# Two mixture-of-experts stages: 48 units become 43, with another way of routing the rows to them

**Profiler page.** How to read it: one execution, slowest core, us unless ns; L and a number is a source line. 1 busy time by engine, 2 the same in 40 slices (tenths; PEclk the granted TensorE clock), 3 DMA queues, 4 the chain that set the end, 5 groups by cost and what they waited for, 6 DMA issues and landing times.

```text
span 4209.6 us, 55366 instructions; the slowest of 8 cores (4147.6 to 4209.6 us)
## 1 busy us (share of the span) xinstructions
PE 3322.2 (79%) x19904; PEld 1558.4 (37%) x19904; DVE 1171.8 (28%) x2008; ACT 1313.0 (31%) x1825; POOL 1055.3 (25%) x1136
## 2 busy tenths in 40 slices
PE   4878966196997989989999355599984459899992
PEld 2322213043443544535445144333321224455541
DVE  4546654100000000000000567655553501110004
ACT  4545554121222221222221112455562312122210
POOL 2000000423223332333323365100000233333223
PEclk9999988597998999999999655899997779999996
DMA  6997063579999999999999778999999447787767
GB/s 121 197 116 95 11 86 95 142 157 205 196 187 199 202 200 202 192 208 204 206 199 192 222 235 245 120 111 109 110 110 118 102 175 270 245 276 252 221 202 254
DMA packets 244644, 735.76 MB, mean 175 GB/s; under 512 B 60432, under 2 KB 77072, under 8 KB 236192
## 3 DMA queue, kind: packets, MB, share of 16 engines
q0 software_dynamic: 177296, 592.73, 73.9%
q1 hardware_dynamic: 67088, 139.48, 10.4%
HBM read 933.09 MB, written 206.05 MB: 271 GB/s over the span
## 4 chain that ended last, share of the span: by engine, by line
PE 63%; DMA 16%; issue 8%; DVE 7%; another core or an unknown queue 2%; ACT 2%; POOL 1%; DVEq 0%; SPq 0%; ACTq 0%; POOLq 0%
PE psA L728 6%; PE psy L728 6%; PE psA L708 6%; PE psB L708 6%; PE psy L708 5%; PE psB L728 5%; PE ptb L708 5%; PE ptb L728 5%; PE ptb L306 5%; PE psy L363 4%; DMA cpowers<-sb_AR 4%; DMA sb_AR<-w1t,sb_widx 3%; PE ptb L301 3%; PE psy L367 2%; DMA sb_AR<-w2cast,sb_widx 2%
## 5 line engine op out<-in xcount | busy, mean ns | idle before, releaser
L728 PE MATMUL psy<-sb_AR 128*128 128x512 bf16 x1344 | 390.4, 388 | 37.0 <-DMA sb_AR<-w2t,sb_widx 28.0
L728 PE MATMUL psA<-sb_AR 128*128 128x512 bf16 x1344 | 392.5, 389 | 33.8 <-DMA sb_AR<-w2t,sb_widx 25.1
L380 ACT ACTIVATE sb_AR<-psA 128x1024 bf16<-128x1024 f32 x320 | 301.0, 941 | 172.2 <-PE psA L334 171.5
L627 POOL DMA_INDIRECT sb_AR<-w1t,sb_widx x240 | 225.0, 938 | 503.1 <-PE psB L728 123.6
L627 POOL DMA_INDIRECT sb_AR<-w2cast,sb_widx x240 | 228.7, 953 | 459.9 <-PE psA L708 104.8
L380 ACT ACTIVATE sb_AR<-psB 128x1024 bf16<-128x1024 f32 (+1 forms) x320 | 273.8, 856 | 220.3 <-PE psB L334 218.6
L306 PE MATMUL ptb<-sb_AR 128*128 128x512 bf16 x1024 | 310.3, 400 | 40.0 <-DMA sb_AR<-cattn 16.6
L363 PE MATMUL psy<-sb_AR 128*64 128x512 bf16 (+3 forms) x1280 | 245.5, 378 | 91.4 <-DVE sb_sq L420 59.1
L708 PE MATMUL psA<-sb_AR 128*128 128x512 bf16 (+3 forms) x1536 | 293.4, 345 | 29.2 <-ACT sb_AR L667 18.3
L708 PE MATMUL psB<-sb_AR 128*128 128x512 bf16 (+3 forms) x1536 | 288.3, 341 | 11.1 <-ACT sb_AR L755 5.3
L728 PE MATMUL ptb<-sb_AR 128*128 128x512 bf16 x960 | 293.3, 379 | 0.0
(11 more groups left out here) (231 smaller groups left out, 4100.9 us busy)
## 6 DMA issues: line engine op xcount, KB each, us to landing
yrows<-sb_AR SPq DMA_DIRECT2D x36, 1024.0 KB
w2cast<-w2t POOLq DMA_DIRECT2D x32, 1024.0 KB, 38.7
w1cast<-w POOLq DMA_DIRECT2D x32, 1024.0 KB, 38.6
w2cast<-w POOLq DMA_DIRECT2D x32, 1024.0 KB, 38.1
sb_AR<-xgroup SPq DMA_DIRECT2D x18, 1024.0 KB
xgroup<-sb_AR SPq DMA_DIRECT2D x24, 512.0 KB, 21.5
sb_x<-x SPq DMA_DIRECT2D x4, 2048.0 KB, 23.9
xspill<-sb_x SPq DMA_DIRECT2D x4, 2048.0 KB, 21.5
```

What stands on the lines that cost most here:

```text
L380: e.activation(sb3(u["probsT"][:, p0:p0 + 1024], 2)[:, :, c0:512], sb3(u["sps"][i % 2], 2)[:, :, c0:512], AF.Exp, scale=0.125).then_inc(s[ ...
L627: e.indirect_dma_start(ring[:, (c % RING) * 2048:(c % RING) * 2048 + 2048], None, src, bass.IndirectOffsetOnAxis(widx[:, col:col + 1], 0)) ...
L728: mm = e.matmul(yb[t], h[:, fs * 512 + t * 128:fs * 512 + t * 128 + 128], ring[:, w0:w0 + 512], start=(fs == 0), stop=(fs == nfs - 1))
```

**Old kernel.**

| what | value |
|---|---|
| measured, median of 3 | 4209.7 us (4200.02 to 4213.8) |
| profiled execution | 4211.16 us, its span 4209.6 us (core 1) |
| busy share of the span | TensorE 79%, VectorE 28%, ScalarE 31%, GpSimd 25% |
| DMA | mean 175 GB/s; software queue 73.9%, hardware queue 10.4% |
| the chain that ended last | TensorE 63%, DMA 16%, issue 8%, VectorE 7% |
| layer 0: first output matmul; first expert matmul | at 659.83 us; at 850.39 us |
| layer 0's expert stage, 1000 to 2200 us | software queue 93.2%, hardware queue 7.9% of the 16 engines |
| layer 1: first output matmul; first expert matmul | at 3232.81 us; at 3414.70 us |
| layer 1's expert stage, 3500 to 4100 us | DMA 65 to 84% busy, TensorE 89 to 100% |

**Task.**

```
x = x + attention0(layernorm(x))        # 16 heads of 64, causal, projections 1024x1024
x = x + experts0(layernorm(x))          # 8 experts, top 2, 1024 -> 4096 -> 1024, gelu, biases
x = x + long_convolution(layernorm(x))  # 16 states, kernels from powers of q = 1 - sigmoid*sigmoid
h = layernorm(x, w1); h = h + attention1(layernorm(h, ln1_w))
x = x + (h + experts1(layernorm(h, ln2_w)))   # 8 experts, top 2, 1024 -> 2048 -> 1024, gelu
# experts: logits = x @ router; the two largest; weights softmax of the two;
#          y = sum over the two of weight * (gelu(x @ w1[e] + b1[e]) @ w2[e] + b2[e])
```

**Modification.** The slots become eight of 4 units, four of 2 and three of 1 (43 units), each given in turn to the expert with most units left. `xgroup` becomes a region of 2048 rows for each expert (17408 rows with a spare part), so a row's place there needs only its rank within its expert: routing is split in four blocks of four tiles, done beside the output stage, and the rows are written block by block. Rows are fetched per unit by indirect loads on GpSimd's queue. Zeroing covers the larger `xgroup` from a 128x256 tile of zeros. In layer 0, 12 of 16 pieces of each second matrix are cast (before 8), all ahead of the load of the output projection; in layer 1, 6 of 8 (before 8). Two casts run at a time, before four.

```diff
-SIZES = (4,) * 9 + (3, 3, 2, 2, 1, 1)
-ORDER = (0, 13, 1, 2, 14, 3, 11, 4, 5, 12, 6, 9, 7, 8, 10)
+SIZES = (4,) * 8 + (2,) * 4 + (1,) * 3
+ORDER = (0, 12, 1, 8, 2, 3, 13, 4, 9, 5, 10, 6, 14, 7, 11)
+XROWS = 8 * 2048 + 1024
+ZD = XROWS // 1024
-CW2 = 8
+CW2 = 12
+CW2_1 = 6
 def cast(e, g, dst, dst0, src, src0, piece):
-    if piece >= 4:
-        e.wait_ge(g["ct%d" % (piece % 4)], 16 * (piece // 4))
+    if piece >= 2:
+        e.wait_ge(g["ct%d" % (piece % 2)], 16 * (piece // 2))
...
 # out_tensor, in the loop over tiles (out_scalar and out_vector call mo_logits, mo_choose, mo_place)
+            if k >= 4 and k % 4 == 0:
+                mo_rank(e, m, u, k // 4 - 1)
...
 # mo_gpsimd
-    mo_scatter(e, s, u, xg, 0)
-    e.wait_ge(*s("ix", 4))
+    e.wait_ge(*s("ix", 5))
...
-        if c == 4:
-            mo_scatter(e, s, u, xg, 1)
+        if c == 2:
+            e.wait_ge(*s("sc", 512))
+            mo_rows(e, s, u, xg, 0)
+        if c == 6:
+            mo_rows(e, s, u, xg, 1)
+        if k == 2 and 1 <= slot < NS - 1:
+            e.wait_ge(*s("xp", TILES0[slot]))
+            mo_rows(e, s, u, xg, slot + 1)
...
+def mo_rows(e, s, u, xg, k):
+    for t in range(SLOTS[k]):
+        r0, col = (k % 2) * 4096 + t * 1024, 272 + ORDER[k] * 4 + t
+        e.indirect_dma_start(u["xrow"][:, r0:r0 + 1024], None, xg,
+                             bass.IndirectOffsetOnAxis(u["widx"][:, col:col + 1], 0)
+                             ).then_inc(s["xr%d" % (k % 2)], 16)
+def mo_scatter(e, s, u, xg, xg_ready=None):
     for t in range(NT):
+        if t % 4 == 0:
+            e.wait_ge(*s("sp", t // 2 + 2))
+        for k in range(2):
+            e.indirect_dma_start(xg, bass.IndirectOffsetOnAxis(
+                u["spos"][:, k * 16 + t:k * 16 + t + 1], 0),
+                u["lnt"][:, t * DM:(t + 1) * DM], None).then_inc(s["sc"], 16)
...
 # cv_power (VectorE, between attention steps)
     if g == 0:
-        e.wait_ge(*ring_free)
-        e.wait_ge(*s("kz", 48))
         e.memset(sb3(wr, 16)[:, :, 0:1], 1.0).then_inc(s["wm"], 1)
...
 # sync
-            for k in range(ROWS // 256):
-                e.dma_start(xg[k * 256:k * 256 + 256, :].rearrange("(p r) c -> p (r c)", p=128),
-                            AR[:, 65536:67584]).then_inc(g["zg"], 16)
+            for k in range(ZD):
+                e.dma_start(xg[k * 1024:k * 1024 + 1024, :].rearrange("(p r) (h c) -> p (r h) c",
+                                                                      p=128, h=4),
+                            zero.rearrange("p (r c) -> p r c", r=1).to_broadcast([128, 32, 256])
+                            ).then_inc(g["zg"], 16)
...
 # gpsimd, layer 0
-            cast_w2(e, g, w2b, w2d0, 0, 4 * CW2 - 8)
+            cast_w2(e, g, w2b, w2d0, CW2, 16, 0, 0, 4 * CW2)
             e.wait_ge(*a0("fu", FIRST[NG]))
             e.dma_start(sb3(at["wo"], 8), cmaj(od, 0, DM, 0, DM)).then_inc(a0["wo"], 16)
-            cast_w2(e, g, w2b, w2d0, 4 * CW2 - 8, 4 * CW2)
             cv_table_gpsimd(e, c0, cv, cp)
-            mo_gpsimd(e, m0, mo, 16, w1d0, w2d0, b1d, b2d, xg, w2_ready=cast_done(g, 4 * CW2),
-                      xg_ready=g("zg", 16 * (ROWS // 256)), w2_some=w2b)
+            mo_scatter(e, m0, mo, xg, xg_ready=g("zg", 16 * ZD))
+            e.wait_ge(*c0("kt", 16))
+            mo_gpsimd(e, m0, mo, 16, w1d0, w2d0, b1d, b2d, xg, w2b, CW2,
+                      w2_ready=cast_done(g, 4 * CW2))
 # gpsimd, layer 1
-            cast_1(e, g, w1b1, w1d1, 0, 8, 32)
-            cast_1(e, g, w2b1, w2d1, 32, 0, 24)
+            cast_w1(e, g, w1b1, w1d1, 4 * CW2, 8, 32)
+            cast_w2(e, g, w2b1, w2d1, CW2_1, 8, 4 * CW2 + 32, 0, 16)
...
             e.dma_start(sb3(at["wo"], 8), cmaj(cpd, 0, DM, 0, DM)).then_inc(a1["wo"], 16)
-            cast_1(e, g, w2b1, w2d1, 32, 24, 32)
+            cast_w2(e, g, w2b1, w2d1, CW2_1, 8, 4 * CW2 + 32, 16, 4 * CW2_1)
```

More of the change, by code:

```diff
@@ L461, in out_tensor @@
             e.wait_ge(*ln("tp_ev", k + 1))
+            if k >= 4 and k % 4 == 0:
+                e.wait_ge(*m("lg", k // 4))
+            if k >= 5 and k % 4 == 1:
+                e.wait_ge(*m("rk", k // 4))
             for ct in range(NC):
@@ L504, in out_vector @@
             ln_weigh(e, ln, raw, wrow, u["lnt2"], tt - 2)
-SIZES = (4,) * 9 + (3, 3, 2, 2, 1, 1)
-ORDER = (0, 13, 1, 2, 14, 3, 11, 4, 5, 12, 6, 9, 7, 8, 10)
+        if tt >= 8 and tt % 4 == 0:
+            mo_choose(e, m, u, tt // 4 - 2)
+        if tt >= 9 and tt % 4 == 1:
+            mo_place(e, m, u, tt // 4 - 2)
+    mo_choose(e, m, u, 3)
+    mo_place(e, m, u, 3)
+SIZES = (4,) * 8 + (2,) * 4 + (1,) * 3
+ORDER = (0, 12, 1, 8, 2, 3, 13, 4, 9, 5, 10, 6, 14, 7, 11)
 SLOTS = tuple(SIZES[k] for k in ORDER)
 NS = len(SLOTS)
-ROWS = sum(SIZES) * 128
+UNITS_ALL = sum(SIZES)
+ROWS = UNITS_ALL * 128
 ROW0 = [sum(SIZES[:k]) * 128 for k in ORDER]
 TILES0 = [sum(SLOTS[:k]) for k in range(NS + 1)]
+PARITY0 = [sum(SLOTS[k % 2:k:2]) for k in range(NS + 2)]
+XROWS = 8 * 2048 + 1024
+ZD = XROWS // 1024
 RING = 12
-MO_SEMS = ("rt_w rt lg rc sig a rank pos ix b10 b11 sc xr0 xr1 xp xe h h_ev wc y y_ev ys0 ys1 b20 b21"
-           " cb sa" + "".join(" w%d" % k for k in range(RING))
+MO_SEMS = ("rt_w rt lg rc sig a rank rk cnt sp ru pos ix b10 b11 sc xr0 xr1 xp xe h h_ev wc y y_ev ys0"
+           " ys1 b20 b21 cb sa" + "".join(" w%d" % k for k in range(RING))
            + "".join(" gt%d" % k for k in range(12)))
-K_WT, K_ID, K_PAIR, K_PIECE, K_SLOT, K_ROW, K_P, K_ONE, K_OWN, K_LATER = (
-    0, 8, 16, 20, 28, 44, 60, 61, 72, 80)
+(K_WT, K_ID, K_UNIT, K_TIE, K_REGION, K_PLACE, K_Z, K_FIRST, K_ROW, K_P, K_ONE, K_OWN, K_LATER) = (
+    0, 8, 16, 32, 40, 48, 64, 80, 96, 112, 113, 121, 129)
+K_COLS = 145
 def route_consts():
-    k = np.zeros((128, 96), dtype=np.float32)
+    k = np.zeros((128, K_COLS), dtype=np.float32)
     p = np.arange(128, dtype=np.float32)
@@ L534, in route_consts @@
     k[:, K_ID:K_ID + 8] = np.arange(8)
-    k[:, K_PAIR:K_PAIR + 4] = 384.0 + 512.0 * np.arange(4)
-    k[:, K_PIECE:K_PIECE + 3] = 128.0 * np.arange(3)
-    k[:, K_SLOT:K_SLOT + NS] = np.arange(NS)
+    k[:, K_UNIT:K_UNIT + 16] = 128.0 * np.arange(16)
+    k[:, K_TIE:K_TIE + 8] = (np.arange(8) - 8.0) / 64.0
+    k[:, K_REGION:K_REGION + 8] = 2048.0 * np.arange(8)
+    k[:, K_PLACE:K_PLACE + NS] = [128.0 * sum(SIZES[:j]) for j in range(NS)]
+    k[:, K_Z:K_Z + NS] = 128.0 * np.array(SIZES)
+    k[:, K_FIRST:K_FIRST + NS] = np.arange(NS) > 0
     k[:, K_ROW:K_ROW + 16] = 128.0 * np.arange(16) + p[:, None]
@@ L555, in mo_chunk_done, with cast_w2, cast_w1, mo_gpsimd @@
     return s("wc", slot * (nw - 2) + dh * (nw // 2 - 1) + q + 1)
-CW2 = 8
+CW2 = 12
+CW2_1 = 6
 def cast(e, g, dst, dst0, src, src0, piece):
-    if piece >= 4:
-        e.wait_ge(g["ct%d" % (piece % 4)], 16 * (piece // 4))
+    if piece >= 2:
+        e.wait_ge(g["ct%d" % (piece % 2)], 16 * (piece // 2))
     e.dma_start(dst[dst0:dst0 + 256, :],
-                src[src0:src0 + 256, :]).then_inc(g["ct%d" % (piece % 4)], 16)
-def cast_w2(e, g, dst, src, first, last):
+                src[src0:src0 + 256, :]).then_inc(g["ct%d" % (piece % 2)], 16)
+def cast_w2(e, g, dst, src, chunks, of, piece0, first, last):
     for i in range(first, last):
-        x, k = i // (CW2 // 2), i % (CW2 // 2)
-        cast(e, g, dst, i * 256, src, x * 2048 + k * 256, i)
-def cast_1(e, g, dst, src, piece0, first, last):
+        x, k = i // (chunks // 2), i % (chunks // 2)
+        cast(e, g, dst, i * 256, src, x * of * 128 + k * 256, piece0 + i)
+def cast_w1(e, g, dst, src, piece0, first, last):
     for i in range(first, last):
-        cast(e, g, dst, i * 256, src, i * 256, 4 * CW2 + piece0 + i)
+        cast(e, g, dst, i * 256, src, i * 256, piece0 + i)
 def cast_done(g, pieces):
-    return [(g["ct%d" % k], 4 * pieces) for k in range(4)]
-def mo_gpsimd(e, s, u, nw, w1, w2, b1, b2, xg, w1_ready=(), w2_ready=(), xg_ready=None,
-              w2_some=None):
+    return [(g["ct%d" % k], 8 * pieces) for k in range(2)]
+def mo_gpsimd(e, s, u, nw, w1, w2, b1, b2, xg, w2_some, some, w1_ready=(), w2_ready=()):
     pos, widx, ring = u["pos"], u["widx"], u["ring"]
-    if xg_ready is not None:
-        e.wait_ge(*xg_ready)
-    e.wait_ge(*s("pos", 2))
-    mo_scatter(e, s, u, xg, 0)
-    e.wait_ge(*s("ix", 4))
+    e.wait_ge(*s("ix", 5))
     for c in range(NS * 2 * nw):
         slot, k = c // (2 * nw), c % (2 * nw)
-        if c == 4:
-            mo_scatter(e, s, u, xg, 1)
+        if c == 2:
[6 more added lines that the diff above has]
+            mo_rows(e, s, u, xg, slot + 1)
         if c >= RING:
@@ L623, in mo_gpsimd @@
         src = w1 if k < nw else w2
-        if w2_some is not None and nw <= k < nw + CW2:
-            col = 272 + ORDER[slot] * CW2 + k - nw
+        if nw <= k < nw + some:
+            col = 332 + ORDER[slot] * some + k - nw
             src = w2_some
@@ L640, in mo_gather @@
     if first == 0:
+        e.wait_ge(*s("pos", 2))
         e.wait_ge(*s("ys0", 16 * NS))
```

(163 more changed lines are left out.)

170 lines of the change are left out of this document (67 added, 103 removed).

**Outcome.** Change in run time: +4.2%.

The changed kernel takes 4377.49 us (median of 4, 4364.36 to 4422.5) against 4210.73 us for the kernel before in the same runs: ratio 1.042, 95% interval 1.0338 to 1.0501. It is slower.

What follows compares the result with a forecast made beforehand. Bounds: software-queue transfers during both attentions, the routing gap, and the expert stages (layer 0 held by DMA, layer 1 by TensorE). 4210 less 277 of gains plus 125 of delay gave 4058 us; predicted 4055, range 3960 to 4200.

Steps and rivals of the forecast that it cites:

- the cost of the longer zeroing and casting in layer 0's attention: Layer 0's attention: more casts and zeroing, with power stores queued behind it, start the output stage 125 us later.
- its strongest way to the other side: Layer 0's attention: power stores stuck behind zeroing, some 400 us stall, about 4330 us; all slower outcomes together 0.15.
- 23 MB more at 297 GB/s, doubled for short runs: Layer 0's attention: zeroing grows from 12.6 to 35.7 MB in 512-byte runs, 78 us more, likely twice that.
- 48 casts in place of 24: Layer 0's attention: 24 more weight pieces cast at 9 us each, 216 us more.
- the some 150 us before 560 us: Layer 0's attention: idle time of some 150 us before 560 us, read from the rate row.
- Five units fewer and more bf16 weights in layer 0: Layer 0's expert stage, held by DMA: 60 weight pieces become bf16 and fewer rows move, gaining 95 us.
- The full 138 us of TensorE time: Layer 0's expert stage: five units fewer at 27.6 us each save 138 us of TensorE, but DMA holds the stage.
- Five units fewer in layer 1: Layer 1's expert stage, held by TensorE: at 13.8 us a unit, a gain of about 62 us.
- Fewer casts ahead of layer 1's projection weights: Layer 1: eight pieces fewer ahead of the projection weights remove most of a 55.5 us wait, gaining 50 us.
- Routing beside the output stage: Routing gaps shrink, less the routing steps moved into the VectorE-paced output stages: gains of 25 and 45 us.

Runs made afterwards that it cites:

- zeroing last: The changed kernel with its 17 zeroing transfers issued behind the power stores and their reads in SyncE's program: 4039.73 us, ratio 0.9501 to the kernel before.
- four variants: The changed kernel with zeroing last (4039.73 us), casts after the zeroing (4108.24 to 4366.54 us), 4096-byte zeroing runs (4330.66 us), or four casts in flight (4401.81 us).

**Why the prediction was wrong.**

The prediction was faster, 4055 us in a range of 3960 to 4200; measured was 4377.49 us, slower by 4.2%. The main cause is the zeroing of the enlarged row buffer in DRAM (35.7 MB in 512-byte runs, before 12.6 MB in 4096-byte runs), which stands in SyncE's program ahead of the stores of the convolution's powers. Beside the weight casts it moved 0.31 MB in 200 us, one of its issues took 449.96 us, and VectorE waited 454.7 us in the middle of layer 0's attention for a power store that SyncE had not been able to issue. With nothing changed but the place of the zeroing, behind the power stores, the kernel took 4039.73 us against 4250.28 us for the kernel before in the same runs: 5% faster. With the zeroing left in place and the casts held back until it had landed, the long wait was gone too. The zeroing is both longer and in shorter runs; in 4096-byte runs at the same place it still held VectorE for 21.4 to 466.8 us, and one of the old size in short runs was not tried, so what each of the two adds is not separated.

The step that failed is the cost of the longer zeroing and casting in layer 0's attention, "I estimate the output stage starts 125 us later". It measured 378.9 us on core 1 (651.3 to 1030.2). The prediction had the mechanism in its strongest way to the other side, that power stores stay stuck behind zeroing that shares badly with casts and attention stalls some 400 us, with 4330 us as its time, and gave all slower outcomes a chance of 0.15. What misled was to price the zeroing by bytes: 23 MB more at 297 GB/s, doubled for short runs. Bytes are not what was short. Alone, the 512-byte packets ran at 332 GB/s. Beside the casts the queues take turns by the packet: a packet of the cast queue took 3.2 us and 21.8 KB on average (the long ones 4.8 us and 32.8 KB), and a turn of the zeroing brought about 500 bytes. The rows before the change could have told this: in 200 to 400 us of the kernel before, the cast queue and the power stores sent 973 and 993 packets with 21.04 and 1.81 MB.

The 125 us were also made of a wrong count, the other way. The prediction had 48 casts in place of 24, 216 us more. The kernel before has 32, of which the last 8 run from about 560 us on, still inside attention; 16 are new. With the zeroing behind the power stores (below: zeroing last) the first output matmul came at 656.6 us on core 1, 5.3 us later than before: the new casts fitted into the some 150 us before 560 us in which the queues had stood idle. That 4055 us lies near that kernel's 4039.73 us is luck: a delay that was 120 us too large there met gains that were 92 us too large.

The gains came in sum on one core and not on the one that sets the time. The prediction put them at 277 us; core 1 shows 288.2, core 5, the slowest, 109.6, and core 1 with the zeroing behind the power stores 184.9. By term:

- Five units fewer and more bf16 weights in layer 0: 95 us predicted for an expert stage that DMA holds, 112.4 measured on core 1 (1456.3 to 1343.9), and 88.0 with the zeroing last. The full 138 us of TensorE time did not come; the software queue stayed at 95.5% of the engines between 1300 and 2500 us.
- Five units fewer in layer 1: 62 predicted, 68.2 measured (63.6 with the zeroing last), against 69 us by TensorE's price of a unit. That stage is TensorE's.
- Fewer casts ahead of layer 1's projection weights: 50 predicted, 53.7 measured for the whole stretch from the expert stage to the output stage (47.0 with the zeroing last); TensorE's wait of 55.5 us for these weights was gone.
- Routing beside the output stage: 25 us in layer 0 and 45 in layer 1 predicted, 20.8 and 25.7 measured on core 1. This term was too large. The output stage itself got longer, with the routing steps now in it: in layer 1 its first to last output matmul took 102.2 us instead of 75.0. And on core 5 the two stretches got longer, by 43.9 and 16.1 us; with the zeroing last core 1 lost 15.2 us in layer 0 and gained 0.2 in layer 1.

That last point no term had. Cores 4 to 7 took 205.1 to 240.4 us between layer 0's first output and first expert matmul, cores 0 to 3 175.3 to 180.2, and in every other profiled kernel with the new routing one die was behind in the same way. On core 5 ScalarE stood for 40.91 and 22.68 us there, which nothing within the core released. With smaller losses in later stages, 27.4 us in layer 1's routing the largest, core 5 ended 120.6 us behind core 1 (4420.9 against 4300.3 us), where before core 1 was the slowest. The cause of the pauses is not shown.

The delay of the output stage is less than the wait that made it: on core 1 the wait was 456.7 us and the delay 378.9, 77.8 less. Before the change VectorE had waited 38.7 and 35.1 us there for power stores, 73.8 us together; after the stall no cast was left to compete, and these waits were gone. That they are the difference is argued from the sizes, no run separates them.

**What to carry to other kernels.**

A transfer of many short runs is cheap by bytes and dear by turns: count its packets on each engine and ask what the other queue sends in the turn between. Bulk work that nobody needs soon should be issued behind the small transfers that an engine waits for, not ahead of them, and not beside casts from DRAM to DRAM; here, moving it behind them changed a loss of 4.2% into a gain of 5%. When a wait is dropped because its buffer is no longer shared, look for the second order that it kept: here the powers stopped waiting for the zeroing by semaphore and went on waiting for it in SyncE's program. And read a gain on the core that sets the time: core 1 gained 288.2 us behind attention, the slowest core 109.6.

**What the runs showed of the hardware that was not expected.**

- A DMA instruction can hold its issuing engine very long: one of SyncE's lasted 449.96 us, against a median of 6.3 us, while the first transfers of its queue took up to 487.1 us to land.
- Two queues that both have work send about one packet each in turn, short or long: 2620 and 2617 (projection loads and 512-byte zeros), 960 and 959 (casts and power stores), 768 and 768 (casts and 4096-byte zeros). It is no guarantee: beside the casts the 512-byte packets of the zeroing got 614 turns to 992, and on another core 325 to 994, which nothing here explains.
- 512-byte stores from SBUF to DRAM reached 332 GB/s alone, above the 299 GB/s of the best slice of the 4096-byte zeroing before, which shared its engines with projection loads.
- A cast from float32 to bf16 from DRAM to DRAM went in packets of 32.8 KB that held an engine about 4.8 us (with the short ones between them 21.8 KB and 3.2 us on average), and two or four casts in flight gave the same rate, about 110 GB/s written.
- The four cores of one die can be some 25 to 65 us slower than the other four in the same stretch of the same program (205.1 to 240.4 us against 175.3 to 180.2), with pauses that the trace puts down to nothing in the core; it was cores 4 to 7 in the changed kernel and cores 0 to 3 in its four variants.
